# Radial split, row search, layer norm and projections of a two-layer graph network in one block of steps instead of two blocks

**Profile.** One profiled execution on the slowest core, in us unless ns is written; L12 is line 12 of the kernel. 1 busy time (PEld: TensorE's weight loads), 2 busy tenths in 40 slices (PEclk: granted clock), 3 DMA queues, 4 the chain that ended last, 5 costly groups with the idle time before them and its releaser, 6 DMA issues. The chain is left out here.

```text
span 9399.6 us, 210359 instructions
## 1 busy us (share of the span) xinstructions
PE 7772.2 (83%) x45667; PEld 6077.6 (65%) x45667; DVE 8056.3 (86%) x20388; ACT 6312.3 (67%) x18922; POOL 6280.0 (67%) x5685
## 2 busy tenths in 40 slices
PE   0738888888888888888888888589899999999945
PEld 0528788787887787787878878444455555555535
DVE  3449999999999999999999999655688888888845
ACT  2428888888888888888888888422466666666621
POOL 0477777777777777777777777352577777777756
PEclk9999999999999999999999999755799999999977
DMA  5324444444444444444444444311476666677643
GB/s 174 120 71 114 110 112 110 110 112 110 111 111 110 111 111 110 112 111 110 113 109 110 112 110 111 101 52 38 145 227 221 224 222 226 225 227 226 226 129 96
DMA packets 973559, 1267.05 MB, mean 135 GB/s; under 512 B 256323, under 2 KB 713094, under 8 KB 971462
## 3 DMA queue, kind: packets, MB, share of 16 engines
q0 software_dynamic: 268480, 460.88, 20.1%
q10 hardware_dynamic: 342912, 472.92, 14.3%
q1 hardware_dynamic: 362118, 332.69, 12.2%
HBM read 735.00 MB, written 530.81 MB: 135 GB/s over the span
## 5 line engine op out<-in xcount | busy, mean ns | idle before, releaser
L715 POOL DMA_INDIRECT feat<-src_table,e_pack x1664 | 1997.5, 1200 | 973.6 <-issue 454.8
L1591 POOL DMA_INDIRECT m_gs<-conv_table,m_pack x1664 | 1776.8, 1068 | 709.5 <-issue 522.2
L715 POOL DMA_INDIRECT feat_d<-dst_table,e_pack x1664 | 1838.2, 1105 | 507.2 <-issue 506.3
L1665 ACT ACTIVATE m_orow<-bank 128x384 f32<-128x384 f32 x1664 | 816.6, 491 | 775.6 <-PE bank L1716 765.7
L1716 PE MATMUL bank<-m_mid,m_eq 128*128 128x384 f32 x3328 | 1267.6, 527 | 0.0
L1041 PE MATMUL bank<-ident,stg 128*128 128x128 f32 (+1 forms) x4992 | 741.8, 307 | 280.0 <-DVE stg L755 280.0
L934 ACT ACTIVATE st<-bank 128x512 f32<-128x512 f32 (+1 forms) x1248 | 670.2, 592 | 437.8 <-PE bank L1041 391.9
L1716 PEld LDWEIGHTS bank<-m_mid,m_eq 128*128 128x128 f32 x3328 | 636.5, 201 | 466.7 <-issue 168.9
L963 PE MATMUL bank<-ha,eq 128*128 128x164 f32 x3328 | 618.0, 333 | 350.4 <-issue 347.9
L1041 PEld LDWEIGHTS bank<-ident,stg 128*128 128x128 f32 (+1 forms) x4992 | 631.5, 153 | 384.1 <-DVE stg L755 380.1
L1024 PE MATMUL bank<-W,prods 96*128 96x168 f32 x3328 | 862.5, 341 | 8.4 <-issue 7.1
(11 more groups left out here) (308 smaller groups left out, 20768.2 us busy)
## 6 DMA issues: line engine op xcount, KB each, us to landing
agg<-m_orow ACTq DMA_DIRECT2D x832, 384.0 KB
agg<-orow ACTq DMA_DIRECT2D x416, 336.0 KB
e_drow<-in_dst_flat SPq DMA_DIRECT2D x416, 256.0 KB
e_xs<-rbf_parts SPq DMA_DIRECT2D x832, 48.0 KB
m_xs<-rbf_parts SPq DMA_DIRECT2D x832, 48.0 KB
feat<-src_table,e_pack POOLq DMA_INDIRECT x1664
feat_d<-dst_table,e_pack POOLq DMA_INDIRECT x1664
m_gs<-conv_table,m_pack POOLq DMA_INDIRECT x1664
```

The costliest lines, as they stand in the source:

```text
L715: pool.indirect_dma_start(out=out[:, j, 0:D], out_offset=None, in_=table, in_offset=bass.IndirectOffsetOnAxis(ap=idx[s][:, col + j:col + j ...
L1591: pool.indirect_dma_start(out=gs[s][:, j, :], out_offset=None, in_=conv_table, in_offset=bass.IndirectOffsetOnAxis(ap=idx[s][:, j:j + 1], ...
L1665: act.activation(orow[q][:, :, j, :], banks[3 + j][:, 0:AGG1].rearrange("p (h c) -> p h c", h=2), ACT.Copy)\
```

**Starting point.**

| | us |
|---|---|
| time before, median of 3 runs (lowest, highest) | 9415.33 (9409.19, 9422.33) |
| profiled execution: its time; its span | 9401.46; 9399.6 |
| first block: split period; last split store issued; next block's first transfer | 14.8; 206; 237.4 |
| second block: load of all nodes ends, statistics begin | 259.2; 262.9 |
| second block: first level of the search done | 468.8 |
| second block: last projections | about 492 |
| second level of the search, one batch | 10.03 |
| edge loop, first transfer | 626.1 |
| granted TensorE clock 0 to 700, 700 to 760, 760 to 1000 us; whole span | 1.00, 0.97, 0.96; 0.922 |

**Task.**

```python
edge_index = jnp.stack([src, dst])
x = _layernorm(x + _L0_gnn_ref(x, edge_attr_16, edge_attr_4, ..., edge_index), axis=-1)
x = _layernorm(x + _L1_gnn_ref(x, node_vec1, edge_attr_16, edge_attr_4, src, dst, ...), axis=-1)

# _L0_gnn_ref, the part that the kernel prepares per node
s_n, v_n = _equiv_layernorm(s, v, gamma_s, beta_s, gamma_v)
msg_s = (s_n @ Ws_src)[src] + (s_n @ Ws_dst)[dst]
msg_v = jnp.einsum('ncx,cd->ndx', v_n, Wv_src)[src] + jnp.einsum('ncx,cd->ndx', v_n, Wv_dst)[dst]
w1 = rbf @ W_rbf                      # rbf is edge_attr_16
...                                   # attention over the edges of a destination, segment sums
```

**Change tried.** The two blocks become one. Its loops are unrolled over 15 steps (14 with node batches, 13 with split pieces, one to drain). In step n, ScalarE rounds piece n and the remainder of piece n-1, takes the roots for batch n, moves the tiles of batch n-1 through the projection and issues its two table stores itself; VectorE makes the remainder of piece n and the low part of piece n-1, the statistics of batch n, compares two gathered batches of the row search (2n and 2n+1 of 28), and scales batch n. Node rows come in a batch at a time into two buffers instead of all at once; a split piece is loaded when its buffer's remainder has been taken instead of when the stores are done. The index of the first level is made ahead of the constants. The constants' arithmetic is the same.

```diff
@@ sync @@
-                    hold(sp, dma_w, 128)
-                    for b in range(SB + 1):
-                        if b < SB:
-                            hold(sp, stored, 48 * (b - 1))
-                            sp.dma_start(xin[b % 2][:, :], rbf_v[:, 2048 * b:2048 * b + 2048])\
-                                .then_inc(split_load[b % 2], 16)
-                        ...
-                    hold(sp, stored, 48 * SB)
...
-                    sp.dma_start(X[:, :, :], ins["x"].rearrange("(p k) d -> p k d", k=NK)).then_inc(xload, 16)
...
+                    for n in range(STEPS):
+                        if n < NB:
+                            need(sp, normed, 2 * (n - 1))
+                            sp.dma_start(X[n % 2][:, :, :], x_v[:, batch(n).cols, :]).then_inc(x_in[n % 2], 16)
+                        if n < SB:
+                            need(sp, rest_done, n - 1)
+                            sp.dma_start(xin[n % 2][:, :], rbf_v[:, 2048 * n:2048 * n + 2048])\
+                                .then_inc(split_load[n % 2], 16)
+                        ...
+                        if 1 <= n <= SB:
+                            c = slice(2048 * n - 2048, 2048 * n)
+                            for i, part_done in enumerate((hi_done, mid_done, low_done)):
+                                need(sp, part_done, n)
+                                sp.dma_start(parts_v[i][:, c], xp[(n - 1) % 2][i][:, :]).then_inc(stored[(n - 1) % 2], 16)
+                    sp.wait_ge(made, 8)
+                    ... (stores of constants, as before)
@@ gpsimd @@
+                    for k in range(2 * NB):
+                        lvl, q = k // NB, k % 2
+                        ...
+                        if k % NB == 0:
+                            pool.wait_ge(lvl_idx, lvl + 1)
+                        need(pool, batch_done, k - 1)
+                        pool.tensor_copy(idx_s[q][:, :], level_i[:, batch(k % NB).cols]).then_inc(idx_copied, 1)
+                        pool.wait_ge(idx_copied, k + 1)
+                        settle(pool)
+                        for j in range(U):
+                            pool.indirect_dma_start(...).then_inc(rows_in[q], 16)
@@ scalar @@
+                    act.wait_ge(wload, 176)
+                    for n in range(STEPS):
+                        m, a = batch(n), batch(n - 1)
+                        if n < SB:
+                            act.wait_ge(split_load[n % 2], 16 * (n // 2) + 16)
+                            need(act, stored[n % 2], 48 * (n // 2))
+                            act.activation(xp[n % 2][0][:, :], xin[n % 2][:, :], ACT.Copy).then_inc(hi_done, 1)
+                        if 1 <= n <= SB:
+                            act.wait_ge(rest_done, n)
+                            act.activation(xp[(n - 1) % 2][1][:, :], xrest[(n - 1) % 2][:, :], ACT.Copy)\
+                                .then_inc(mid_done, 1)
                         if m is not None:
                             act.wait_ge(varred, m.n * 2 + 2)
                             act.activation(stat_s[:, :], stat_s[:, :], ACT.Sqrt)
                             act.activation(stat_v[:, :], stat_v[:, :], ACT.Sqrt).then_inc(rooted, 1)
                         if a is None:
-                            return
+                            continue
...                      (the seven tiles of batch a, as before)
+                        act.wait_ge(tabbed, a.n * U + U)
+                        act.dma_start(src_v[:, a.cols, :], tab[a.q][:, :, 0:D]).then_inc(tab_out[a.q], 16)
+                        act.dma_start(dst_v[:, a.cols, :], tab[a.q][:, :, D:2 * D]).then_inc(tab_out[a.q], 16)
@@ vector, behind the constants @@
-                    batches(dve, NB, first_level)
...
-                    batches(dve, NB, second_level)
+                    for n in range(STEPS):
+                        if n < SB:
+                            dve.wait_ge(hi_done, n + 1)
+                            need(dve, low_done, n - 1)
+                            dve.tensor_tensor(xrest[n % 2][:, :], xin[n % 2][:, :], xp[n % 2][0][:, :], ALU.subtract)\
+                                .then_inc(rest_done, 1)
+                        if 1 <= n <= SB:
+                            q = (n - 1) % 2
+                            dve.wait_ge(mid_done, n)
+                            dve.tensor_tensor(xp[q][2][:, :], xrest[q][:, :], xp[q][1][:, :], ALU.subtract)\
+                                .then_inc(low_done, 1)
+                        if n < NB:
+                            statistics(batch(n))
+                            for k in (2 * n, 2 * n + 1):
+                                if k == NB:
+                                    between_levels()
+                                (first_level if k < NB else second_level)(batch(k % NB))
+                            scaled_rows(batch(n))
                     dve.wait_ge(batch_done, 2 * NB)
```

More of the change, by code:

```diff
@@ L197, in build @@
         with ExitStack() as ph:
-            wload, cut_load = sem("wload"), sem("cut_load")
+            U = NODE_BATCH
+            wload = sem("wload")
             split_load = [sem(f"split_load{i}") for i in range(2)]
-            stored, eye, prod, made, dma_w = (sem("prep_stored"), sem("eye"), sem("gate_product"),
-                                              sem("prep_vector"), sem("prep_moved"))
+            stored = [sem(f"prep_stored{i}") for i in range(2)]
+            eye, prod, made, dma_w = sem("eye"), sem("gate_product"), sem("prep_vector"), sem("prep_moved")
             hi_done, mid_done, rest_done, low_done = (sem("split_hi"), sem("split_mid"), sem("split_rest"),
@@ L373, in build @@
-        with ExitStack() as ph:
-            U = NODE_BATCH
-            X = sb("X", [P, NK, D], F32, ph)
+            X = [sb(f"x_batch{i}", [P, U, D], F32, ph) for i in range(2)]
             scr = sb("scr", [P, U, V], F32, ph)
@@ L406, in build, with batch @@
             dst_v = dst_table.rearrange("(p k) d -> p k d", k=NK)
+            x_v = ins["x"].rearrange("(p k) d -> p k d", k=NK)
             last_rows = ins["last"].rearrange("(b t) -> b t", t=P)
+            rbf_v = ins["rbf_t"].rearrange("c (h n) -> (c h) n", h=8)
+            parts_v = [rbf_parts[i].rearrange("c (h n) -> (c h) n", h=8) for i in range(3)]
+            def batch(n):
+                return Batch(n, n % 2) if 0 <= n < NB else None
+            STEPS = max(SB, NB) + 1
+            MOVED = 128 + 16 * (H + 6)
             with nc.Block() as block:
@@ L420, in _ @@
-                    batches(sp, NB, step)
-                    for q in range(2):
-                        hold(sp, tab_out[q], 32 * (NB // 2))
+                    sp.dma_start(sup[:, :], ins["sup"].partition_broadcast(P)).then_inc(sup_in, 16)
+                    sp.dma_start(W[:, :], ins["weights"]).then_inc(wload, 16)
+                    for c in range(8):
+                        sp.dma_start(wr[16 * c:16 * c + 16, :], ins["rbf_w"]).then_inc(wload, 16)
+                    sp.dma_start(dsts[:, :, :], ins["dst_rows"].rearrange("(b t) e -> t b e", t=P))\
+                        .then_inc(wload, 16)
@@ new lines, in _ @@
+                    sp.dma_start(node_a[:, :], ins["node_a"]).then_inc(wload, 16)
+                    for n in range(STEPS):
[6 more added lines that the diff above has]
+                                .then_inc(split_load[n % 2], 16)
+                        if n == 1:
+                            need(sp, made, 3)
+                            for c, wp in enumerate((0, 1, 2, 0, 1, 2, 0, 1)):
+                                sp.dma_start(rbf_w[16 * c:16 * c + 16, :], wparts[wp][16 * c:16 * c + 16, :])\
+                                    .then_inc(dma_w, 16)
+                        if 1 <= n <= SB:
[3 more added lines that the diff above has]
+                                sp.dma_start(parts_v[i][:, c], xp[(n - 1) % 2][i][:, :]).then_inc(stored[(n - 1) % 2], 16)
@@ new lines, in _ @@
+                    sp.wait_ge(made, 8)
+                    for i in range(2):
+                        sp.dma_start(dst_parts[i].rearrange("(b t e) -> t b e", t=P, e=P), part_b[i][:, :, :])\
+                            .then_inc(dma_w, 16)
+                    for h in range(H):
+                        sp.dma_start(edge_cut.rearrange("g (j h) e -> h (g j) e", h=H)[h]
+                                     .rearrange("(b t) e -> t b e", t=P), cut[:, :, :]).then_inc(dma_w, 16)
+                    sp.dma_start(carry0[0:1, :], zrow[0:1, 0:AGG0]).then_inc(dma_w, 16)
@@ L424, in _ @@
+                    for h in range(2):
+                        sp.dma_start(agg1[h][EP:EP + 1, :], zrow[0:1, :]).then_inc(dma_w, 16)
+                    sp.wait_ge(ends_made, 2)
+                    sp.dma_start(before_run[1:P, :], nf[0:P - 1, NK - 1:NK]).then_inc(dma_w, 16)
+                    for i in range(2):
+                        sp.wait_ge(stored[i], 48 * ((SB + 1 - i) // 2))
+                    sp.wait_ge(dma_w, MOVED)
                 @block.gpsimd
```

(117 more changed lines are left out.)

195 lines of the change are left out of this document (33 added, 162 removed).

**Predicted.** No single engine bound the changed part: first-block transfer waits, then projections and gathers. Start 56, steps 336, level stop 10, minus 5, last tiles 33, end 6 made 436 instead of 626 us: 9225 us, between 9175 and 9290.

**Outcome.** New time over old: 0.9839, so faster.

| | before | changed |
|---|---|---|
| median, us | 9413.10 (4 runs) | 9259.03 (4 runs, 9250.18 to 9269.31) |
| profiled execution: time; span | 9401.46; 9399.6 | 9250.18; 9248.4 |
| granted TensorE clock over the span | 0.922 | 0.914 |

The ratio is 0.9839, 95% interval 0.9826 to 0.9851: 154 us, 1.6%, faster. The predicted time was 9225 us, with a range of 9175 to 9290.

A forecast was written before the change was run, and what follows sets the result against it.

The forecast's parts named there:

- the front: Everything before the first edge loop: forecast to end at 436 us instead of 626, so 190 us less.
- The step's length: Merged block: ScalarE/VectorE chain about 11.5 us, seven tiles 14.6, filling about 1, store issue 0.9; 28 us a step.
- The last split step: Merged block, last step with a split piece: about 5 us shorter than the other steps.
- the start and the end: Merged block: step 0 and first statistics until about 56 us; at the end, last tiles 33, store landing and block end 6.
- The stop between the levels: Row search in the merged block: the second level can't gather before the first has ended, 10 us once.
- Nothing behind changes in its instructions: After 626 us, edge loops and node steps: instructions unchanged, so no time difference was put in the sum.
- Its rival: Both edge stages, without idle stretch ahead, get a lower clock: 2.5% longer, 219 us, giving 9445 us; slower: 0.03.

**Why the prediction was right in the front and missed behind it.**

**The main cause of the outcome.** The kernel is 154 us faster because the edge loop of layer 0 starts at 426.9 us instead of 626.1, 199 us earlier. Before, the split of the radial inputs stood in a block of its own, 14.8 us a piece, of which ScalarE waited 10.8 for a load; in the merged block no load of it but the first ends a wait. With the split and the constants put back in their own block the edge loop started at 571.1 us, so hiding them is worth 144 of the 199 us, and the rest of the merge 55. Of the 199 us, 41 are lost again in layer 1's edge stage, whose code did not change, and 6 in the last node step, where the kernels of this study differ by up to 9 us without a pattern that I can name.

**The step's length: right.** The prediction made the merged step a chain across ScalarE, VectorE and TensorE, from the split's copy over the statistics to the previous batch's seven tiles and two stores, 28 us in all; the trace has 27.3. That it is this chain and not the two gather batches beneath it, 20.1 us, was shown twice: without the split in it the step fell to 20.1 to 22.0 us, and with the second level's gathers taken out of the steps it stayed at 27.3. Eleven steps at 0.7 us less are 8 of the 9 us by which the front, put at 436 us, was too long. The last split step was 2.0 us longer than the prediction had it, and the start and the end together 3.0 us shorter.

**The stop between the levels: right.** It was put at 10 us and took 9.8: the second level's indices need the first to be complete, and the first seven gathers then take 228.57 - 220.04 = 8.5 us and their landing, as one wait of VectorE for 10.96 us shows. By itself behind the steps, the second level made the front 109 us longer.

**"Nothing behind changes in its instructions": true, and the step built on it failed.** The prediction took it to mean that nothing behind changes in time. Its rival had the edge stages at a lower granted clock, and in layer 1 they were: 0.95 instead of 0.97 over 2,250 us of the loop, and the stage took 2495.6 us instead of 2454.5. But the cause that it named, the missing idle stretch ahead, was wrong. With 102 us of idle time added without a block the stage stayed long, 2511.7 us; with a block that holds one memset and no idle time to speak of it was short, 2460.2 us, and the kernel 38 us faster than the changed one.

The forecast of 9225 us was 34 us below the measured 9259: the front was 9 us shorter than forecast, and 47 us came behind it that had no term. That the time lies in the range nonetheless is in part luck: the range's width was meant for doubt in the length of the steps, and it took up a loss that the prediction had left out.

**What it was instead.** At each return of layer 1's edge loop ScalarE idles before its tanh: 0.45 us in the kernel before, 0.63 in the changed one, against 0.21 in the middle of the loop. Over eleven kernels, the one before, the changed one and nine variants, the gap and the stage go together: 0.45 with 2436 to 2461 us, 0.55 with 2478, 0.63 with 2496 to 2512. Where ScalarE's program has the same length the gap is the same: 0.63 in all three kernels with 1,699 instructions, 0.45 in all five with 1,703, though VectorE's programs differ among them. Five one-element copies on ScalarE alone, at the head of its steps, made its program 1,703 instructions long instead of 1,699, brought the gap back to 0.45, and took 66 us from the kernel: 9193.10 us, 220 less than before the change. The other engines' programs kept their length in that run. So the place of ScalarE's loop in its instruction stream, which the unrolled block had moved, sets the gap and with it most of the lost time; the gap alone doesn't set the stage, which took 2436 to 2461 us at 0.45.

How 0.18 us become 41 can be read in the loop. TensorE is the busiest engine of this stage, 2,060 of 2,250 us, and the gap passes to it: VectorE waits for the tanh 1.09 us at the return instead of 0.90 (as measured with the one memset in front), TensorE for VectorE's product 1.24 instead of 1.03. The loop has 103 passes, which makes at most 103 x 0.21 = 22 us. The rest goes with the clock. The timeline and the windows of the changed kernel (in the windows: busy us and number of instructions of PE, PEld, DVE, ACT, POOL, then granted clock, DMA share, GB/s) show one such fall. TensorE had been idle 1.24 us, and 2 us later eight matmuls take 4.36 us instead of the 2.85 of their neighbours, at a grant of 0.51, the lower of the two levels (1.2 GHz):

```profile
6947.01 2.85 PE L1707 MATMUL bank<-m_mid,m_eq 128*128 128x384 f32 x8
6949.79 0.40 PE L1684 MATMUL bank<-m_xs,rbf_w 128*64 128x512 bf16 x1
6951.43 1.53 PE L1692 MATMUL bank<-W,m_hid 64*128 64x192 f32 x8 [1.24 <-DVE m_mid L1637]
6952.94 0.52 PE L1698 MATMUL bank<-m_drow,ones 2*128 2x512 bf16 x1
6953.39 4.36 PE L1707 MATMUL bank<-m_mid,m_eq 128*128 128x384 f32 x8
```

```profile
6945.00:6953.00 8.00, 6.76 (x28) 4.24 (x27) 6.71 (x18) 5.43 (x15) 6.26 (x6) 1.00 0.71 232
6953.00:6956.00 3.00, 3.00 (x5) 1.53 (x6) 2.96 (x10) 0.49 (x1) 2.31 (x3) 0.51 0.70 221
6957.00:6965.00 8.00, 7.27 (x30) 4.41 (x28) 5.66 (x15) 6.02 (x16) 5.26 (x6) 1.00 0.63 202
```

Summed over windows of 10 us, TensorE had the lower clock for 164 us of the loop in the kernel before, 218 us in the changed one, 181 us with the one memset in front and 137 us with the five copies. Counted by pass, from one return to the next, the 102 passes of each kernel are of two kinds, with and without a stretch at the lower clock:

| kernel | gap | passes with | mean us with | mean us without |
|---|---|---|---|---|
| before | 0.45 | 47 | 23.4 | 21.8 |
| changed | 0.63 | 63 | 23.5 | 21.9 |
| one memset in a block in front | 0.45 | 52 | 23.4 | 21.8 |
| five copies on ScalarE | 0.45 | 40 | 23.3 | 21.7 |

Sixteen more such passes at some 1.6 us are about 25 of the 41 us, an estimate from these rows; the rest is that passes of either kind are 0.1 to 0.2 us longer. In all eleven kernels there are 40 to 54 such passes at a gap of 0.45, 56 at 0.55 and 63 to 74 at 0.63, and most of the stretches (52 of 63 in the changed kernel) begin 5.5 to 7.5 us behind the tanh at the return, shortly after TensorE's wait there. That the longer gap makes the falls more frequent is read from this order; no run changed the clock alone. The Trainium skill, TensorE: Matmul & The Clock Gate, "HAM oscillation — how this bites in real kernels", describes a matmul loop whose clock falls at each wait for a transfer, there 3 to 5 us long. This trace agrees that the clock can fall again and again in a loop, but here the falls come behind waits of about 1.2 us for VectorE. Over the loop the windows read:

```profile
6500.00:8750.00 2250.00, 2060.26 (x7069) 1188.19 (x7070) 1927.35 (x5103) 1374.94 (x3533) 1681.03 (x1570) 0.95 0.68 221
```

for the changed kernel, and for the kernel before

```profile
6700.00:8950.00 2250.00, 2074.16 (x7202) 1197.13 (x7202) 1963.76 (x5202) 1401.42 (x3600) 1710.87 (x1602) 0.97 0.70 225
```

**What stays open.** Why four places in ScalarE's stream change the gap isn't shown. The Trainium skill, Runtime: NRT & Kernel Launch, "Instruction fetch mechanics", says that a taken branch whose target lies outside the pages at hand forces a fetch before execution goes on. That the place matters fits it; but the page of the changed kernel lists 21 and 35 packets on the instruction queues for the whole kernel, fewer than the 103 passes of this loop alone, so a fetch at each return isn't what this trace shows. The programs' lengths with a gap of 0.45 us (1471, 1703, 1706), 0.55 (1669) and 0.63 (1699) follow no rule that I found. The five copies gave a shorter stage (2436.0 us) than the other kernels with the same gap (2453 to 2461) mostly because fewer of its passes have a stretch at the lower clock, 40 instead of 47 to 54; why they are fewer is open. So not all of the 66 us that the copies took from the kernel is shown to go with the gap: the four kernels that reached the same gap and the same length of program by a further block brought the stage down by 35 to 42 us, the copies by 60.

The stage of layer 0 did not react: it took 5448.5 to 5452.0 us in all eleven kernels. Its busiest engine is VectorE, 246.45 of 250 us; that a wait of ScalarE is hidden behind it is the likely reason, not a tested one.

**What to carry to other kernels.**

Take for the length of a step in a merged block the chain that crosses the engines in their program order, not the busiest engine: here ScalarE's own first copy stood ahead of the statistics that it then waited 7.2 us for. A block whose waits are for its own transfers is worth hiding (144 of its 237 us were gained, as the steps that hide it became 27.3 us long instead of 20 to 22). And when code ahead of a loop changes, compare the loop's own stage in both traces: the gap at the loop's return on each engine shows in one line whether the loop was moved to a worse place, and a few dummy instructions on that engine may be worth more than the next optimisation (66 us here; how many would do it can't be said ahead, as the gap followed no rule).

**What was not expected of the hardware.**

- A stage with an unchanged loop of 103 passes took 2436 to 2512 us over eleven kernels that differ only ahead of it. Its gap at the return took three values, 0.45, 0.55 and 0.63 us, and four more instructions ahead of it in ScalarE's program changed 0.63 to 0.45.
- TensorE's granted clock fell to the lower level again and again in a loop in which it was busy for 2,060 of 2,250 us and never idle for more than 1.31 us at a time, 137 to 218 us in all of a loop of some 2,300 us.
- The kernel before varied from 9387.60 to 9427.60 us over runs beside the experiments (medians 9408.36 to 9413.56), the kernel with the copies only from 9188.65 to 9194.62.
